# Row sums by PE with squares by ScalarE, and the features gathered and transposed in another order, in a two-layer recurrent ranking model

## The chip, the cores and the metric

The kernel runs on one core of a Trainium2 chip. The metric is the device time of one execution in microseconds (us). Engines are called as in the profile: PE is TensorE's matmul, PEld its weight load, DVE is VectorE, ACT is ScalarE, POOL is GpSimd, SP is SyncE, which here only issues DMAs. L512 is line 512 of the kernel before.

## What is computed

The batch has 1024 rows. All is float32.

```python
pooled = max(emb_item[past_interactions], axis=1)            # 10 past items
sess = concat([emb_item[past_sess], emb_act[actions]], 2)    # 30 steps, 256 wide
sess = bigru(bigru(sess, layer 0), layer 1)                  # both directions, 64 wide each
pooled_sess = max(sess, axis=1)
emb_concat = concat([e_item, pooled, e_price, e_city, e_last, e_impidx], 1)
s = sum(emb_concat, 1); sum_sq = (s * s)[:, None]
sq_sum = sum(emb_concat * emb_concat, 1)[:, None]
second = 0.5 * (sum_sq - sq_sum)
concat = 15 features of 128: the six above, item * pooled, item * last, pooled_sess, e_lci,
         e_lcimp, e_lii, item * lci, imp * lii, e_cp
h = relu(batchnorm(concat) @ w1.T + b1)                      # 1920 -> 1852
h = concat([cont, h, sum_sq, sq_sum, second, cont * cont, neighbor_prices], 1)
y = sigmoid(relu(batchnorm(h) @ w2.T + b2) @ wout + bout)    # 1920 -> 256 -> 1
```

The GRU step is r = sigmoid(xr + hr), z = sigmoid(xz + hz), n = tanh(xn + r * hn), h = (1 - z) * n + z * h. Batchnorm takes its mean and variance over the 1024 rows.

## The kernel before

Features lie on the 128 partitions and the batch along the columns. A step's 1024 columns are two chunks (c = 0, 1) of 512. An *item* N = 2 S + c is one chunk of one step S; layer 0 has items 0 to 59, layer 1 items 60 to 119. Both directions run together, each on 64 partitions.

**One item.** PE makes the `x_product` (L486 and L490; in layer 0 also L495 and L500 from a one-hot of the actions) and the `h_product` (L512 for r and z, L521 for hn) into PSUM. ACT makes the gates (L703, L706, L707) and the tanh (`new`, L716). DVE makes the rest: `head` (L928, r * hn), then `cell` (L934, L936, L941, and L946 which writes the new h). While the tanh runs, DVE takes the running maximum of layer 1's h (`take_max`, L994) and, in items of the first steps of layer 1, the statistics of the features (L1008). DVE's order for layer 1 is cell of one chunk, then head of the other. h lies in two buffers; in layer 0 SP stores each new h to DRAM (L301, L302), and DVE may write a buffer again only when its store two steps earlier has landed (the wait of L945). Layer 1 loads its x from there.

**PSUM.** There are eight banks of 512 columns. Before, r and z of both chunks are banks 0 to 3, xn banks 4 and 5, hn banks 6 and 7. In the first 14 steps bank 7 takes transposes, both chunks share one hn bank (`own = 0`), and PE waits for the other chunk's `head` ahead of L521 (L517, L518).

**Gathers.** POOL issues every embedding lookup as an indirect DMA of 128 rows (L375), in one written order. First come 15 pairs of session steps (8 lookups per column of ids), in two buffers that PE's transposes free. Then come the past columns 0 to 9 (column 0 straight into a feature's buffer, the others into a ring of four) and five features: item, last item, last clicked item, city, city-platform. DVE folds past columns into their maximum (`past_max`, L954) at written steps: behind the steps in `PAST_AT`, and the last two beside the last items of layer 0. POOL waits for the last pair's transposes before past column 1, and for x products of layer 0 before the first feature (that feature's buffer holds layer 0's x until then).

**Between the layers.** PE waits for all feature gathers and for the last h of layer 0. Then it transposes six features (L576) and looks up four small ones with one-hots (L581), in four pairs of banks in turn; ACT (L765) and DVE (L983) copy them out alternately, the even and the odd ones. DVE copies the odd ones behind the last `past_max`. Then DVE clears `other` and the first h of layer 1, and PE waits for all ten copies before layer 1's first product.

**Sums of rows.** When the copies are done POOL makes four product features (L429), and then the sums that `s` and `sq_sum` need, over six features:

```python
link(G.tensor_tensor(acc[:, 0, :], XH[:, x0, :], XH[:, x1, :], ALU.add))
link(G.tensor_tensor(acc[:, 1, :], XH[:, x0, :], XH[:, x0, :], ALU.mult))
link(G.tensor_tensor(sq, XH[:, x1, :], XH[:, x1, :], ALU.mult))
for x in REFERENCE_TILES[2:6]:
    link(G.tensor_tensor(acc[:, 1, :], acc[:, 1, :], sq, ALU.add))
    link(G.tensor_tensor(acc[:, 0, :], acc[:, 0, :], XH[:, x, :], ALU.add))
    link(G.tensor_tensor(sq, XH[:, x, :], XH[:, x, :], ALU.mult))
```

With one last add they are 16 operations of 128x1024. In the dense stage, behind the products of the fourth feature, PE sums `acc` over partitions with a column of ones (L663), and ACT and DVE place the three rows in `other`. POOL waits for the features' statistics before it normalises them and splits them in a high and a low part (L450 to L453), beside the later items of layer 1.

**Dense stage.** Fifteen tiles of the first dense layer (L611, three products for each of 11 features; L603 and L617 for the four small ones) alternate with the second dense layer (L641).

Of the kernel before, what the change touches and what calls it, by code (L numbers as in the profile page):

```python
# [5 lines left out]
ALU = mybir.AluOpType  # L6
# [7 lines left out]
P = 128  # L14
H = 64
T = 30
B = 1024
BT = B // P
C = 2
# [4 lines left out]
PAST_AT = (16, 17, 18, 21, 23, 25, 27)  # L24
# [19 lines left out]
EARLY = 8  # L44
ROWS = 128
# [6 lines left out]
def rec_kernel(nc, d, out):  # L52
# [5 lines left out]
    with ctx:  # L58
# [105 lines left out]
        acc = work[:, 8 * B:10 * B].rearrange("p (k b) -> p k b", k=2)  # L164
        sq = E[:, 0].rearrange("p t e -> p (t e)")
# [12 lines left out]
        sum2 = h1[0:1, 0, :]  # L178
# [42 lines left out]
        s_acc = sem("row_sums_accumulated")  # L221
# [149 lines left out]
        def _(pool):  # L371
# [15 lines left out]
            pool.wait_ge(s_t, PAIRS * 4)  # L387

# [23 lines left out]
            for k in range(8, NPAST):  # L412
                past_column(k)
# [10 lines left out]

            pool.wait_ge(s_fe[0], 5)
# [6 lines left out]
            x0, x1 = REFERENCE_TILES[0:2]  # L432
            link(G.tensor_tensor(acc[:, 0, :], XH[:, x0, :], XH[:, x1, :], ALU.add))
            link(G.tensor_tensor(acc[:, 1, :], XH[:, x0, :], XH[:, x0, :], ALU.mult))
            link(G.tensor_tensor(sq, XH[:, x1, :], XH[:, x1, :], ALU.mult))
            for x in REFERENCE_TILES[2:6]:
                link(G.tensor_tensor(acc[:, 1, :], acc[:, 1, :], sq, ALU.add))
                link(G.tensor_tensor(acc[:, 0, :], acc[:, 0, :], XH[:, x, :], ALU.add))
                link(G.tensor_tensor(sq, XH[:, x, :], XH[:, x, :], ALU.mult))
# [18 lines left out]
        def _(pe):  # L458
# [107 lines left out]
            pe.wait_ge(s_h, 2 * T + 2)  # L566
            for k, (slot, x) in enumerate(FEATURES):
                if k >= 4:
                    pe.wait_ge(s_fe[k % 2], (k - 4) // 2 + 1)
                if slot == G_POOL and k < 6:  # L570
                    pe.wait_ge(s_fpool, NPAST)
                for half in range(2):
                    bank = ps[:, 2 * (k % 4) + half, :]
# [11 lines left out]
            for k in range(2):  # L585
                pe.wait_ge(s_fe[k], 5)
# [10 lines left out]
            def table_product(par, w_w1, w_m1e, bank=None):  # L597

                bank = 4 + 2 * par if bank is None else bank
# [7 lines left out]
            def feature_products(par, half, k):  # L607

                bank, cols = ps[:, 4 + 2 * par + half, :], slice(half * CW, (half + 1) * CW)
# [4 lines left out]
            def onehot_products(par, half):  # L614

                for part_k in range(3):
                    last = nc.tensor.matmul(ps[:, 4 + 2 * par + half, :], tab[:, par, part_k, :],  # L617
# [17 lines left out]
            def dense2(n, start=False, stop=False):  # L635

                pe.wait_ge(s_ylo, n + 1)
                for w, x in ((w2_lo, y_hi), (w2_hi, y_lo), (w2_hi, y_hi)):
                    for m2 in range(2):
                        for half in range(2):  # L640
                            last = nc.tensor.matmul(ps[:, 2 * m2 + half, :], w[:, m2 * P:(m2 + 1) * P],  # L641
# [6 lines left out]
            table_product(0, 16, 2, 6)  # L648

            pe.wait_ge(s_lo, 1)  # L650
            for k in range(FD):
# [597 lines left out]
```

## Time and profile before

| | us |
|---|---|
| median of 3 runs | 1155.96 (1155.34 to 1158.81) |
| the profiled execution | 1155.07 |
| its span, first to last instruction | 1153.1 |
| busy: PE, DVE, POOL, ACT | 983.8, 680.4, 469.3, 446.4 |
| layer 0 ends, layer 1's first product | 500.2, 511.4 |

The profile is of one execution. Its span leaves out some 2 us around the first and the last instruction. Times in the rows are us from the span's start unless marked ns. In a row of the order of time come start, duration, engine, line, operation, what is written and read with its size, how many instructions, and in brackets how long the engine had been idle before and what ended that. Rows of several instructions give the time from the first one's start to the last one's end.

### The profile page before, as it was taken

How to read it: one execution, taken by the hardware profiler on the slowest of the kernel's cores; microseconds unless marked ns; L12 is line 12 of the kernel's file. 1: busy time of each engine (PE TensorE's matmuls, PEld its weight loads, DVE VectorE, ACT ScalarE, POOL GpSimd, SP SyncE). 2: the span in 40 equal slices, each digit the busy share in tenths (PEclk: the TensorE clock that was granted, in tenths of full speed). 3: DMA queues.
4: the chain of work that ended last, by engine and by line, in shares of the span. 5: the costliest groups of instructions: out<-in, count | busy, mean ns of one | idle time of the engine just before them, and what ended most of it. 6: DMA issues, size and time to landing. Idle time of an engine off the chain costs nothing.

```text
span 1153.1 us, 14120 instructions
## 1 busy us (share of the span) xinstructions
PE 983.8 (85%) x4955; PEld 442.2 (38%) x4970; DVE 680.4 (59%) x1101; ACT 446.4 (39%) x644; POOL 469.3 (41%) x414
## 2 busy tenths in 40 slices
PE   1777777777689998966799986899799999999996
PEld 0222222222222332331122221222267777777773
DVE  4333244342247776769999999988864433434341
ACT  0334244343245554533356663565631212121122
POOL 6777777777754777749500059400000000000000
PEclk9987789897889999988899999999999999999998
DMA  5999997789996799862233322233302121212110
GB/s 103 71 103 71 69 96 107 75 101 62 63 70 135 84 103 108 128 116 76 73 110 111 121 97 98 85 110 112 120 27 78 39 77 39 77 39 77 39 44 0
DMA packets 35419, 95.55 MB, mean 83 GB/s; under 512 B 11630, under 2 KB 14762, under 8 KB 35372
## 3 DMA queue, kind: packets, MB, share of 16 engines
q0 software_dynamic: 11520, 23.62, 31.8%
q1 hardware_dynamic: 23852, 71.28, 17.8%
q8 instruction: 32, 0.52, 0.2%
q14 instruction: 15, 0.12, 0.0%
HBM read 78.88 MB, written 15.86 MB: 82 GB/s over the span
## 4 chain that ended last, share of the span: by engine, by line
PE 41%; POOL 24%; issue 14%; DVE 13%; DMA 5%; ACT 1%; DVEq 1%; ACTq 0%
POOL work L375 20%; PE ps L611 20%; PE ps L486 5%; DMA work<-in_emb_item,ids_ok 5%; POOL E L375 4%; PE ps L641 4%; DVE work L941 3%; PE ps L512 3%; DVE work L928 3%; DVE work L936 3%; PE ps L490 2%; PE ps L521 2%; DVE XH L994 2%; DVE st L1008 2%; PE ps L617 2%
## 5 line engine op out<-in xcount | busy, mean ns | idle before, releaser
L375 POOL DMA_INDIRECT work<-in_emb_item,ids_ok x312 | 310.5, 995 | 108.1 <-issue 93.6
L512 PE MATMUL ps<-h,wh 64*64 64x512 f32 x960 | 137.4, 620 | 33.4 <-DVE h L946 33.4
L486 PE MATMUL ps<-work,wx 128*64 128x512 f32 x608 | 157.5, 641 | 1.6 <-DVE XH L983 1.6
L928 DVE SCALAR_TENSOR_TENSOR work<-ps,bhh,XH 128x512 f32<-128x512 f32 x60 | 45.0, 750 | 164.3 <-PE ps L521 164.3
L611 PE MATMUL ps<-x_hi,w_lo 128*128 128x512 f32 x330 | 131.4, 398 | 2.1 <-DVE w_lo L1051 2.1
L611 PE MATMUL ps<-x_hi,w_hi 128*128 128x512 f32 x330 | 129.2, 391 | 0.0
L611 PE MATMUL ps<-x_lo,w_hi 128*128 128x512 f32 x330 | 129.1, 391 | 0.0
L521 PE MATMUL ps<-h,wh 64*64 64x512 f32 x480 | 125.1, 599 | 0.0
L471 PE MATMUL ps<-ident,work 128*128 128x128 f32 x240 | 46.9, 327 | 86.8 <-DMA work<-in_emb_item,ids_ok 73.5
L828 ACT ACTIVATE h<-ps,b 128x512 f32<-128x512 f32 x30 | 20.5, 687 | 185.2 <-PE ps L617 150.7
L716 ACT ACTIVATE work<-work,bih 128x512 f32<-128x512 f32 x60 | 43.4, 723 | 109.3 <-DVE work L934 109.3
L934 DVE TENSOR_TENSOR work<-work,ps 128x512 f32<-128x512 f32 x120 | 82.3, 686 | 3.8
L941 DVE SCALAR_TENSOR_TENSOR XH<-XH 128x512 f32<-128x512 f32 x60 | 41.5, 692 | 67.9 <-ACT XH L716 67.6
L486 PEld LDWEIGHTS ps<-work,wx 128*64 128x64 f32 x608 | 38.9, 143 | 108.6 <-issue 105.8
L490 PE MATMUL ps<-work,wx 128*64 128x512 f32 x304 | 80.3, 607 | 0.0
L471 PEld LDWEIGHTS ps<-ident,work 128*128 128x128 f32 x240 | 29.9, 161 | 126.3 <-DMA work<-in_emb_item,ids_ok 100.6
L1058 DVE BATCH_NORM_STATS2 st<-h 128x6 f32<-128x512 f32 x30 | 20.7, 692 | 85.8 <-ACT h L828 84.1
L611 PEld LDWEIGHTS ps<-x_hi,w_lo 128*128 128x128 f32 x330 | 62.4, 189 | 18.7 <-issue 3.6
L611 PEld LDWEIGHTS ps<-x_hi,w_hi 128*128 128x128 f32 x330 | 62.4, 189 | 13.4
L611 PEld LDWEIGHTS ps<-x_lo,w_hi 128*128 128x128 f32 x330 | 62.4, 189 | 12.6
L512 PEld LDWEIGHTS ps<-h,wh 64*64 64x64 f32 x960 | 31.6, 133 | 92.5 <-DVE h L946 55.1
L486 PE MATMUL ps<-XH,wx 128*64 128x512 f32 x192 | 64.7, 706 | 0.0
(182 smaller groups left out, 1541.9 us busy)
## 6 DMA issues: line engine op xcount, KB each, us to landing
work<-layer_h_T SPq DMA_DIRECT2D x60, 512.0 KB, 4.0
layer_h_T<-h SPq DMA_DIRECT2D x60, 256.0 KB
w1r<-in_w SPq DMA_DIRECT2D x16, 960.0 KB, 4.8
work<-in_emb_item,ids_ok POOLq DMA_INDIRECT x312, 8.3
act_rows<-small_ids SPq DMA_DIRECT2D x30, 128.0 KB, 9.4
w2r<-in_w SPq DMA_DIRECT2D x17, 128.0 KB, 2.2
E<-in_emb_item,ids_ok POOLq DMA_INDIRECT x32
wx<-in_wih SPq DMA_DIRECT2D x2, 192.0 KB
```

What stands on the lines that cost most here:

```text
L375: pool.indirect_dma_start(dst, None, table, bass.IndirectOffsetOnAxis(ap=idx.bitcast(U32), axis=0)).then_inc(done, 16)
L471: last = nc.tensor.transpose(ps_t[:, k * P:(k + 1) * P], ring[:, par, f, 4 * half + k, :], ident[:])
L486: nc.tensor.matmul(ps_rz[bank][rows, c, :], wx[l][:, f, gate, :], x[f][:, cols], start=True, stop=False, skip_group_check=True)
L490: last = nc.tensor.matmul(ps_xn[f * H:(f + 1) * H, c, :], wx[l][:, f, 2, :], x[f][:, cols], start=True, stop=(l == 1), skip_group_check=True)
L512: last = nc.tensor.matmul(ps_rz[bank][rows, c, :], wh[l][f * H:(f + 1) * H, 0, gate * H:(gate + 1) * H], h[f * H:(f + 1) * H, old, c, :], ...
L521: last = nc.tensor.matmul(ps_hn(c, own)[rows, :], wh[l][rows, 1, rows], h[rows, old, c, :], start=True, stop=True, skip_group_check=True)
L611: nc.tensor.matmul(bank, w[:, par, k, :], x[:, k, cols], start=(k == 0 and w is w_lo), stop=False, skip_group_check=True)
L641: last = nc.tensor.matmul(ps[:, 2 * m2 + half, :], w[:, m2 * P:(m2 + 1) * P], x[:, half * CW:(half + 1) * CW], start=(start and w is w2_lo ...
L716: nc.scalar.activation(n[l][:, c, :], t_buf[:, c, :], ACT.Tanh, bias=bih[:, l, 2:3]).then_inc(s_n, 1)
L928: V.scalar_tensor_tensor(t_buf[:, c, :], ps_hn(c, own), bhh[:, l, 2:3], r[l][:, c, :], ALU.add, ALU.mult)\
L934: V.tensor_tensor(t_buf[:, c, :], t_buf[:, c, :], ps_xn[:, c, :], ALU.add).then_inc(s_t2, 1)
L941: V.scalar_tensor_tensor(n[l][:, c, :], z[l][:, c, :], 1.0, n[l][:, c, :], ALU.subtract, ALU.mult)\
```

## The change

The sums leave POOL. ACT squares the six features by halves, one half in each of the first 12 items of layer 1, between the tanh and the next gates. PE sums the features and the squares over partitions with a column of ones in six later items of layer 1, four products for each feature, each at its own 32 columns of the array, all into bank 7, which keeps the sums until ACT reads them in the dense stage. To free bank 7, PSUM is laid out by chunk (r, z, xn, hn of chunk 0 in banks 0 to 3, of chunk 1 in banks 4 to 7), and in layer 1 both chunks share bank 3 for hn, with the wait for the other chunk's `head`. The dense stage swaps its banks: tiles in 0 to 3, the second dense layer in 4 to 7.

The city-platform feature is gathered before POOL's wait for the last transposes, four past columns instead of three stand before the wait for x products, and city comes last. `PAST_AT` has eight steps, 18 to 27, and one maximum is left behind the last h. The first four features are transposed as soon as the gates of item 58 are done, into chunk 0's banks. Layer 1 starts from the other h buffer; DVE clears it in halves, the first inside item 59. POOL clears `other`.

```diff
-PAST_AT = (16, 17, 18, 21, 23, 25, 27)
+PAST_AT = (18, 19, 20, 21, 22, 23, 25, 27)
+SUMMED = 6
+SUMS_FROM = 2 * T + 13
...
-        ps_rz, ps_xn = (ps[:, 0:2, :], ps[:, 2:4, :]), ps[:, 4:6, :]
+        of_chunk = ps[:].rearrange("p (c k) n -> p c k n", c=C)
+        ps_rz, ps_xn = (of_chunk[:, :, 0, :], of_chunk[:, :, 1, :]), of_chunk[:, :, 2, :]
...
-            return ps[:, 6 + c * own, :]
+            return of_chunk[:, c * own, 3, :]
...
-            pool.wait_ge(s_t, PAIRS * 4)
...
-            for k in range(1, 4):
+            feature(G_CP, "emb_cp")
+            pool.wait_ge(s_t, PAIRS * 4)
+            for k in range(1, 5):
                 past_column(k)
             pool.wait_ge(s_px, 2 + 2 * (PAIRS + 4))
             feature(G_ITEM, "emb_item")
-            past_column(4)
+            past_column(5)
+            past_column(6)
             feature(G_LAST, "emb_item")
-            past_column(5)
+            past_column(7)
             feature(G_LCI, "emb_item")
-            past_column(6)
+            past_column(8)
+            past_column(9)
             feature(G_CITY, "emb_city")
-            past_column(7)
-            feature(G_CP, "emb_cp")
-            for k in range(8, NPAST):
-                past_column(k)
...
+            pool.wait_ge(s_px, 2 + 2 * T)
+            G.memset(other[:], 0.0).then_inc(s_c2, 1)
...
-            x0, x1 = REFERENCE_TILES[0:2]
-            link(G.tensor_tensor(acc[:, 0, :], XH[:, x0, :], XH[:, x1, :], ALU.add))
...
-            G.tensor_tensor(acc[:, 1, :], acc[:, 1, :], sq, ALU.add).then_inc(s_acc, 1)
...
             pool.wait_ge(s_fx, 6)
+            pool.wait_ge(s_rows, 1)
...
-            pe.wait_ge(s_h, 2 * T + 2)
+            pe.wait_ge(s_t2, 2 * T + 1)
+            pe.wait_ge(s_z, 2 * T + 1)
             for k, (slot, x) in enumerate(FEATURES):
-                if k >= 4:
-                    pe.wait_ge(s_fe[k % 2], (k - 4) // 2 + 1)
+                if k == 4:
+                    pe.wait_ge(s_h, 2 * T + 2)
+                if FEATURE_AFTER[k] is not None:
+                    pe.wait_ge(s_fe[k % 2], FEATURE_AFTER[k] // 2 + 1)
...
+            def row_sums(k):
+                pe.wait_ge(s_sq, 2 * k + 2)
+                for q, src in enumerate((XH[:, REFERENCE_TILES[k], 0:CW], XH[:, REFERENCE_TILES[k], CW:B],
+                                         squares[k][:, 0:CW], squares[k][:, CW:B])):
+                    last = nc.tensor.matmul(ps[32 * q:32 * q + 1, 7, :], ones[:], src, start=(k == 0),
+                                            stop=(k == SUMMED - 1), tile_position=(0, 32 * q), skip_group_check=True)
+                if k == SUMMED - 1:
+                    last.then_inc(s_rows, 1)
...
                 for c in range(C):
+                    if S == T:
+                        for k in range(2):
+                            pe.wait_ge(s_fe[k], 4 + c)
                     x_product(1, c, S * 2 + c, (xs[:, u, 0, :], xs[:, u, 1, :]), u)
-                    h_product(1, c, S * 2 + c, 1, u)
+                    if SUMS_FROM <= S * 2 + c < SUMS_FROM + SUMMED:
+                        row_sums(S * 2 + c - SUMS_FROM)
+                    h_product(1, c, S * 2 + c, 0, 1 - u)
...
-                if k == 3:
-                    pe.wait_ge(s_acc, 1)
-                    for j in range(2):
-                        for half in range(2):
-                            last = nc.tensor.matmul(ps[0:1, 2 * j + half, :], ones[:],
-                                                    acc[:, j, half * CW:(half + 1) * CW], start=True, stop=True)
-                    last.then_inc(s_rows, 1)
...
+            pe.wait_ge(s_sum, 4)
             dense1(1, 1, 32, 4, between=lambda: dense2(1, start=True))
...
             gates(1, 0, 2 * T)
-            chain_steps(1, T // 2, STATS_END)
+            act.wait_ge(s_fe[1], 5)
+            for N in range(2 * T, 2 * T + 2 * SUMMED):
+                new(1, N % 2, N)
+                k, half = (N - 2 * T) // 2, slice(N % 2 * CW, (N % 2 + 1) * CW)
+                nc.scalar.activation(squares[k][:, half], XH[:, REFERENCE_TILES[k], half], ACT.Square).then_inc(s_sq, 1)
+                gates(1, 1 - N % 2, N + 1)
+            chain_steps(1, T // 2 + SUMMED // 2, STATS_END)
...
+            def zero_first():
+                dve.wait_ge(s_hs[0], 16 * T + 1)
+                V.memset(h[:, 1, 0, :], 0.0)
             for N in range(N_LAST - 3, N_LAST + 1):
                 cell(0, N % 2, N, N // 2 % 2, 32 * (N // 4) + 1,
-                     (lambda: build_onehot(T - 1)) if N == N_LAST - 3 else None)
+                     {N_LAST - 3: lambda: build_onehot(T - 1), N_LAST: zero_first}.get(N))
...
-                if N == N_LAST - 2:
-                    past_max(NPAST - 2)
+            V.memset(h[:, 1, 1, :], 0.0).then_inc(s_h, 2)
             past_max(NPAST - 1)
...
-            V.memset(other[:], 0.0).then_inc(s_c2, 1)
-            for i in range(2):
-                dve.wait_ge(s_hs[i], 16 * T + 1)
-            V.memset(h[:, 0], 0.0).then_inc(s_h, 2)
...
+            V.tensor_copy(sq_row, other[R_SQ:R_SQ + 1, :]).then_inc(s_sum, 1)
...
+FEATURE_BANK = (0, 2, 0, 2, 4, 6, 0, 2, 4, 6)
+FEATURE_AFTER = (None, None, 0, 1, None, None, 2, 3, 4, 5)
```

## Rows read from the trace of the kernel before

**Rows 1.** Busy time of each engine in two stretches of layer 1's start.
```profile
500.00:560.00 60.00, 42.93 (x220) 16.76 (x222) 52.66 (x39) 20.63 (x28) 47.34 (x20) 0.87 0.31 102
560.00:600.00 40.00, 38.85 (x202) 10.75 (x200) 39.42 (x61) 21.27 (x32) 2.63 (x1) 0.99 0.29 102
```
Its columns are the stretch, its length, PE, PEld, DVE, ACT and POOL busy (instructions), granted clock, DMA share, GB/s.

**Rows 2.** Order of time in layer 1, beside POOL's sums.
```profile
524.61 1.09 PE L512 MATMUL ps<-h,wh 64*64 64x512 f32 x8 [1.20 <-DVE h L946]
...
547.46 2.85 DVE L994 TENSOR_TENSOR XH<-XH,h 128x512 f32<-128x512 f32 x1
...
559.95 2.68 POOL L440 TENSOR_TENSOR work<-work,E 128x1024 f32<-128x1024 f32 x1
...
563.96 1.09 PE L512 MATMUL ps<-h,wh 64*64 64x512 f32 x8 [1.15 <-DVE h L946]
```

**Rows 3.** Order of time in layer 1, just behind POOL's sums.
```profile
565.81 0.68 DVE L994 TENSOR_TENSOR XH<-XH,h 128x512 f32<-128x512 f32 x1
...
568.55 1.09 PE L512 MATMUL ps<-h,wh 64*64 64x512 f32 x8
...
572.84 0.74 DVE L928 SCALAR_TENSOR_TENSOR work<-ps,bhh,work 128x512 f32<-128x512 f32 x1
...
574.05 1.02 PE L521 MATMUL ps<-h,wh 64*64 64x512 f32 x4
...
574.34 0.72 ACT L716 ACTIVATE work<-work,bih 128x512 f32<-128x512 f32 x1 [1.81 <-DVE work L934]
```

**Rows 4.** POOL in order of time: after its two waits, and its last gather.
```profile
330.75 0.94 POOL L375 DMA_INDIRECT work<-in_emb_item,ids_ok  x1 [8.96 <-PE ps L471]
...
375.85 1.44 POOL L375 DMA_INDIRECT E<-in_emb_item,ids_ok  x1 [12.09 <-PE ps L500]
...
496.03 1.32 POOL L375 DMA_INDIRECT work<-in_emb_item,ids_ok  x1 [0.31 <-issue]
```

**Rows 5.** DVE in order of time, late in layer 0.
```profile
432.30 0.75 DVE L928 SCALAR_TENSOR_TENSOR work<-ps,bhh,XH 128x512 f32<-128x512 f32 x1 [1.23 <-PE ps L521]
...
442.28 0.75 DVE L928 SCALAR_TENSOR_TENSOR work<-ps,bhh,XH 128x512 f32<-128x512 f32 x1 [1.24 <-PE ps L521]
...
450.44 0.69 DVE L946 TENSOR_TENSOR h<-work,XH 128x512 f32<-128x512 f32 x1 [5.05 <-DMA layer_h_T<-h]
...
463.19 0.74 DVE L928 SCALAR_TENSOR_TENSOR work<-ps,bhh,XH 128x512 f32<-128x512 f32 x1
...
492.43 1.22 DVE L954 TENSOR_TENSOR E<-E,work 128x1024 f32<-128x1024 f32 x1 [5.95 <-DMA work<-in_emb_item,ids_ok]
```

**Rows 6.** Order of time between the layers.
```profile
496.45 0.74 DVE L928 SCALAR_TENSOR_TENSOR work<-ps,bhh,XH 128x512 f32<-128x512 f32 x1
...
499.51 0.69 DVE L946 TENSOR_TENSOR h<-work,XH 128x512 f32<-128x512 f32 x1
...
500.35 6.74 PE L576 MATMUL ps<-ident,E 128*128 128x128 f32 x48 [9.75 <-DVE h L946]
...
507.12 1.23 DVE L983 COPY XH<-ps 128x1024 f32<-128x1024 f32 x1 [0.52 <-PE ps L576]
...
511.43 1.94 PE L486 MATMUL ps<-work,wx 128*64 128x512 f32 x8 [1.56 <-DVE XH L983]
511.48 9.76 POOL L429 TENSOR_TENSOR XH<-XH 128x1024 f32<-128x1024 f32 x4 [14.14 <-DVE XH L983]
```

**Rows 7.** Order of time in the first tile of the dense stage.
```profile
841.21 3.59 PE L663 MATMUL ps<-work,ones 128*1 128x512 f32 x8
844.74 0.50 PE L611 MATMUL ps<-x_hi,w_lo 128*128 128x512 f32 x1
...
847.68 0.42 PE L603 MATMUL ps<-w1r,emb_n 128*32 128x128 f32 x8
```

**Rows 8.** ACT in order of time, around the square roots of the statistics.
```profile
674.46 1.06 ACT L774 ACTIVATE other<-other 20x1024 f32<-20x1024 f32 x1
...
675.53 1.28 ACT L777 ACT_TABLE_LOAD   x1
```

More of the change, by code:

```diff
@@ L162, in rec_kernel @@
         r, z, n = ([tiles[k].rearrange("p (c b) -> p c b", c=C) for tiles in gate_tiles] for k in range(3))
-        acc = work[:, 8 * B:10 * B].rearrange("p (k b) -> p k b", k=2)
-        sq = E[:, 0].rearrange("p t e -> p (t e)")
+        squares = [E[:, k].rearrange("p t e -> p (t e)") for k in range(6)]
         t_buf = work[:, 12 * B:13 * B].rearrange("p (c b) -> p c b", c=C)
@@ L572, in _ @@
                 for half in range(2):
-                    bank = ps[:, 2 * (k % 4) + half, :]
+                    bank = ps[:, FEATURE_BANK[k] + half, :]
                     if k < 6:
@@ L607, in feature_products @@
             def feature_products(par, half, k):
-                bank, cols = ps[:, 4 + 2 * par + half, :], slice(half * CW, (half + 1) * CW)
+                bank, cols = ps[:, 2 * par + half, :], slice(half * CW, (half + 1) * CW)
                 for w, x in ((w_lo, x_hi), (w_hi, x_lo), (w_hi, x_hi)):
@@ L616, in onehot_products @@
                 for part_k in range(3):
-                    last = nc.tensor.matmul(ps[:, 4 + 2 * par + half, :], tab[:, par, part_k, :],
+                    last = nc.tensor.matmul(ps[:, 2 * par + half, :], tab[:, par, part_k, :],
                                             feat_oh[:, half * CW:(half + 1) * CW], start=False, stop=(part_k == 2),
@@ L640, in dense2 @@
                         for half in range(2):
-                            last = nc.tensor.matmul(ps[:, 2 * m2 + half, :], w[:, m2 * P:(m2 + 1) * P],
+                            last = nc.tensor.matmul(ps[:, 4 + 2 * m2 + half, :], w[:, m2 * P:(m2 + 1) * P],
                                                     x[:, half * CW:(half + 1) * CW], start=(start and w is w2_lo),
@@ L685, in _ @@
                 for m in range(2):
-                    last = nc.tensor.matmul(ps[0:1, 4 + half, :], wout[:, m:m + 1], h2[:, m, half * CW:(half + 1) * CW],
+                    last = nc.tensor.matmul(ps[0:1, half, :], wout[:, m:m + 1], h2[:, m, half * CW:(half + 1) * CW],
                                             start=(m == 0), stop=(m == 1))
@@ L805, in _ @@
             act.wait_ge(s_rows, 1)
-            nc.scalar.activation(sum2, ps[0:1, 0:2, :].rearrange("p a b -> p (a b)"), ACT.Square).then_inc(s_sum, 1)
-            nc.scalar.activation(other[R_SQ:R_SQ + 1, :], ps[0:1, 2:4, :].rearrange("p a b -> p (a b)"), ACT.Copy)\
-                .then_inc(s_sum, 1)
+            for half in range(2):
+                cols = slice(half * CW, (half + 1) * CW)
+                nc.scalar.activation(sum2[:, cols], ps[32 * half:32 * half + 1, 7, :], ACT.Square).then_inc(s_sum, 1)
+                nc.scalar.activation(other[R_SQ:R_SQ + 1, cols], ps[64 + 32 * half:65 + 32 * half, 7, :], ACT.Copy)\
+                    .then_inc(s_sum, 1)
             def deviation(par, w_bn):
@@ L827, in relu1 @@
                     act.sem_inc(s_tick_act, 1)
-                    nc.scalar.activation(h1[:, par, half * CW:(half + 1) * CW], ps[:, 4 + 2 * par + half, :], ACT.Relu,
+                    nc.scalar.activation(h1[:, par, half * CW:(half + 1) * CW], ps[:, 2 * par + half, :], ACT.Relu,
                                          bias=b1[:, bass.ds(m, 1)]).then_inc(s_m1e, 1)
@@ L844, in _ @@
                 for half in range(2):
-                    nc.scalar.activation(h2[:, m, half * CW:(half + 1) * CW], ps[:, 2 * m + half, :], ACT.Relu,
+                    nc.scalar.activation(h2[:, m, half * CW:(half + 1) * CW], ps[:, 4 + 2 * m + half, :], ACT.Relu,
                                          bias=b2[:, m:m + 1]).then_inc(s_m2e, 1)
             act.wait_ge(s_y, 1)
-            nc.scalar.activation(y, ps[0:1, 4:6, :].rearrange("p a b -> p (a b)"), ACT.Sigmoid, bias=bout[:])\
+            nc.scalar.activation(y, ps[0:1, 0:2, :].rearrange("p a b -> p (a b)"), ACT.Sigmoid, bias=bout[:])\
                 .then_inc(s_ye, 1)
@@ L922, in build_onehot, with head @@
                     .then_inc(s_oh, 1)
-            def head(l, c, N, own=1):
+            def head(l, c, N, own=None):
+                own = 1 - l if own is None else own
                 dve.wait_ge(s_r, N + 1)
@@ L1086, in tables @@
                     dve.wait_ge(s_m1, w_m1)
-                src = ps[:, 4 + 2 * par if bank is None else bank, 0:P]
+                src = ps[:, 2 * par if bank is None else bank, 0:P]
                 step(1, V.tensor_copy(tab[:, par, 0, :], src))
@@ L1120, in _ @@
             tables(1, 1, None)
-            dve.wait_ge(s_sum, 2)
+            dve.wait_ge(s_sum, 4)
             V.tensor_copy(other[R_SUM2:R_SUM2 + 1, :], sum2).then_inc(s_sum, 1)
-            V.tensor_tensor(other[R_SECOND:R_SECOND + 1, :], sum2, ps[0:1, 2:4, :].rearrange("p a b -> p (a b)"),
-                            ALU.subtract).then_inc(s_sum, 1)
-            dve.wait_ge(s_sum, 4)
+            V.tensor_copy(sq_row, other[R_SQ:R_SQ + 1, :]).then_inc(s_sum, 1)
+            dve.wait_ge(s_sum, 6)
+            V.tensor_tensor(other[R_SECOND:R_SECOND + 1, :], sum2, sq_row, ALU.subtract).then_inc(s_sum, 1)
+            dve.wait_ge(s_sum, 7)
             V.tensor_scalar(other[R_SECOND:R_SECOND + 1, :], other[R_SECOND:R_SECOND + 1, :], 0.5, None, ALU.mult)\
                 .then_inc(s_sum, 1)
-            dve.wait_ge(s_sum, 5)
+            dve.wait_ge(s_sum, 8)
             dve.wait_ge(s_c2, 2)
```

36 lines of the change are left out of this document (14 added, 22 removed).

## The prediction, made before the change was run

> **What bounds the kernel now.** I read the table of stages first, then the order of time around layer 1's start, then POOL's and DVE's own rows in layer 0, and last the rows of the dense stage.
>
> Layer 1's start is slow. Between 500 and 560 us DVE is busy 52.66 of 60 us while POOL is busy 47.34 and PE only 42.93; in the next 40 us, with POOL all but idle, DVE and PE are both nearly full, 39.42 and 38.85 of 40 [rows 1]. The order of time shows what DVE did there: while POOL adds up rows and squares (L433 to L440), a 128x512 maximum takes 2.85 us [rows 2]; after POOL's last one it takes 0.68 [rows 3]. An item (one half batch of one time step) then takes PE 568.55 - 563.96 = 4.59 us [rows 2, 3], but four items, from the h product at 524.61 to that at 563.96, took 39.35 us [rows 2].
>
> The end of layer 0 is set by gathers. POOL stood still 8.96 us until 330.75 and 12.09 us until 375.85, waiting for PE to free buffers; its last gather was issued at 496.03 [rows 4]. Until 442.28 DVE's heads come 9.98 us per two items, that is 4.99 per item, at PE's pace. Then h has to wait 5.05 us for an old h to be stored, and at 492.43 the maximum over a past column has waited 5.95 us for its gather [rows 5]. Layer 0 ends with h at 499.51 + 0.69 = 500.20; the features follow, and layer 1 begins at 511.43, 11.23 us later [rows 6].
>
> In the dense stage the row sums stand in PE's way: L663 at 841.21, and the next product of features at 844.74 [rows 7].
>
> **The change part by part.** The sum is made against the profiled execution, 1155.07 us.
>
> *POOL's sums go.* The 16 adds and squares leave POOL; the four products of L429 (9.76 us) stay [rows 6]. The four items then go at PE's pace, 4 x 4.59 = 18.4 instead of 39.35: 21.0 us less. DVE can follow, since it did in the stretch after [rows 1]. Ahead of them, from layer 1's first product to the h product at 524.61, are 13.2 us [rows 2, 6]. The POOL products will now begin some 1.2 us behind that start, as they wait for the last feature, so they end at 1.2 + 9.8 = 11.0; h and its hand-over add 0.9: 11.9, so 1.3 less (0 to 2).
>
> *Squares on ACT.* 12 squares of 128x512, each between a tanh and the next r gate. A tanh of that size takes 0.72, and ACT idles 1.81 us in an item [rows 3]; DVE uses r only at its next head, so 0. Without that cover it would be 12 x 0.72 = 8.6. ACT's new wait for the last feature stands behind the first gates of layer 1, when that feature is out.
>
> *Row sums on PE.* Six items (the 14th to the 19th of layer 1) get four products with `ones` between the x and h products. PE sets the pace there, so their whole length counts. Today four of them one after another take 844.74 - 841.21 = 3.53, or 0.88 each [rows 7]. Now each has its own 32 columns of the array. The nearest row is L603, also 32 columns at four places: its eight instructions last 0.42 in all for a quarter of the columns [rows 7], which is less than half of what one after another would be. So an item costs from 0.88 (all at once) to 3.53 (in turn); I take 1.1, nearest to L603 less its fixed part, and 6 x 1.1 = 6.6 (5.3 to 21.2).
>
> *The dense stage* loses L663 from PE's path: 3.5 less. DVE's low part of the second weights no longer waits for it. The sums now come from ACT in four half rows and need one more DVE copy; PE waits for ACT's four before the second tile, where bank 7 is written. Between L663's old place and that tile lie the products of seven features, so I cost it at 0; without that cover the four would cost up to 4 x 0.72 = 2.9, by the tanh of as many columns [rows 3].
>
> *One hn bank in layer 1.* PE now waits, before the hn product, for the head of the item before; behind it stand that product and the next x product. The head at 572.84 ends at 573.58, the hn product starts at 574.05 [rows 3]: 0.47 to spare. Later DVE runs further ahead. I take 0.3 for all (0 to 3).
>
> *Features beside the last items.* Now all wait for the last h. After: four of the six transposes need only the last-but-one item's gates. One feature's eight transposes take 6.74 / 6 = 1.12, a DVE copy 1.23 [rows 6], a past maximum 1.22 [rows 5]. From the last h: half a memset 0.5, the last past maximum 1.2, copies 1 and 3 with the transposes between them 3.8, the transposes of 5 about 0.9 behind, copies 5 and 7 2.5, hand-over 0.3: 9.2 until the first item of layer 1, which need not wait for copy 9. So 11.23 - 9.2 = 2.0 less (0 to 3.5). The load of layer 1's first x needs the last store and its own trip; today that chain is done before the features are, and it becomes about equally late. In the last item DVE also waits for the store of step 28; behind that wait stands the last h. It was issued a step, some 10 us, earlier, so 0 (to 3).
>
> *The gathers.* The city-platform gathers fill POOL's first wait, and one more past column the second. 88 gathers stand behind 375.85 now and took 496.03 + 1.32 - 375.85 = 121.5, 1.38 each; 72 will, so the last is issued near 376 + 99 = 475, 22 us earlier, and past 8 and 9 are there when DVE wants them. At PE's pace the last head would come 9 items after 442.28 [rows 5], at 487.2, and the last h 500.20 - 496.45 = 3.75 later [rows 6]: 490.9, 9.3 us earlier than now. But the stream of gathers, which today starts afresh at 375.85 and makes the first store late 70 us later [rows 4, 5], will now run without a gap from 332 on. The late stores will start near 400 and can last to 475. Today three items took 463.19 - 442.28 = 20.91 instead of 14.97 in such a stretch, 28% lost [rows 5]. I take a tenth of the 65 us from 410 to 475, as longer steps store less in the same time and a late step can be made up behind it: 6.5 (bounds 0, and 28% of 83, 23.2). That leaves 2.8 less (9.3 less to 13.9 more).
>
> *Others.* The clearing of `other` moves to POOL, behind the last x product of layer 0 and behind its last gather; SP's small loads wait for it and come no later than now. Zeroing h moves ahead of the features, counted above. The other bank numbers move no work.
>
> Sum: -21.0 - 1.3 + 6.6 - 3.5 + 0.3 - 2.0 - 2.8 = -23.7: 1131.4. The median of the runs shown is 0.9 above the profiled execution. I say 1131.
>
> **The rivals.**
> - *No late stores.* Then the 6.5 go: 1125. For it: fast steps until 442 with POOL issuing all the while. Against it: the 5.05 us wait [rows 5]. The Trainium skill ("DMA: Bandwidth & Descriptors", Queues, rings and completion order) has each DMA engine go round between its queues packet by packet; by that a store would not stand behind the gathers' whole backlog, and this rival would hold.
> - *Row sums in turn.* If the four places do not overlap, 6 x 3.53 instead of 6.6, 14.6 more: 1146. Against it L603 [rows 7]; for it that the weights are one column wide.
> - *Table loads.* If Square is not in the table that holds sigmoid and tanh, each of 12 squares brings a load before and after. A load takes 1.28 [rows 8], so ACT needs 0.72 + 2.57 = 3.3 in 1.81 us of idle time [rows 3]: 1.5 over, times 12, 18 more: 1149. In the trace a square follows the square root with no load between, and the sigmoid after it has one [rows 8]; that does not show Square beside the sigmoid. The Trainium skill ("ScalarE: Activation LUTs", Table sets: the hidden batching unit) has functions loaded in sets, and a load at each change of set; by that rule this rival holds if Square lies in another set than sigmoid, and the load of 1.28 in the trace is what it states.
> - *The sums are not the whole cause.* If half of those 39 us came from the statistics beside them, 10 us less is gained: 1141. Against it, the statistics go on after 564 at 0.68 us a maximum [rows 3].
> - *Slower: stores late all the way.* If all 11 steps behind 375.85 ran at the pace of the worst stretch, 20.91 for three items or 13.9 per step, layer 0 would end 11 x 3.96 = 43.6 after 490.9, 34 us later than now, and the sum gives 1155 + 34 - 21 = 1168. It decides from 9.98 + (9.3 + 20.9) / 11 = 12.7 us per step. Against it: only a part of the stream ran so.
>
> **How the numbers follow.** 0.53 for my sum (1127 to 1137), 0.20 for no late stores, 0.10 for row sums in turn, 0.08 for the sums as half the cause, 0.05 for table loads, 0.04 for the slower one. The range, 1121 to 1147, holds the first four and leaves out the last two. A measurement of this kernel tells from no change what is over about 0.3%, 3.5 us. All but the last case are faster, the table loads only by 0.6%; some of the last two may land near zero: faster 0.95, same 0.015, slower 0.035.
>
> **What would show it.** Right: h products of layer 1 4.59 apart from the third or fourth on; maxima at 0.7 us as soon as POOL's four products are done; some 1.1 us between x and h products at six items; POOL's last gather near 475; layer 0's last h near 497 and layer 1's start 9 us behind; no L663 gap near 841. Wrong: DVE waiting for stores of h in many steps between 400 and 480, table loads around the squares, row sums 3.5 us long, or PE waiting for heads.

## The result, and the profile after

The changed kernel takes 1152.2 us (median of 20 runs, 1144.6 to 1158.8), the kernel before 1155.95 (20 runs, 1152.1 to 1158.8): ratio 0.9969, 95% interval 0.9954 to 0.9984. So 0.3% faster, where 1131 us had been predicted. The profiled execution took 1151.28, its span is 1149.3 against 1153.1. Line numbers below are those of the changed kernel: L960 writes h, L509 and L518 are the h products, L483 and L487 the x products, L435 POOL's four products of features, L590 the row sums, L968 the past maxima.

The first product of layer 1 divides the span into two parts that went opposite ways. From there to the end the kernel before took 1153.1 - 511.43 = 641.7 us, the changed one 1149.3 - 527.69 = 621.6: 20.1 less. Up to there it takes 527.69 - 511.43 = 16.3 more.

**The later part** did as the change meant. The stages (columns as in [rows 1]):
```profile
500.00:560.00 60.00, 55.37 (x322) 20.80 (x318) 49.23 (x67) 32.68 (x48) 10.72 (x5) 0.97 0.36 114
560.00:600.00 40.00, 40.00 (x216) 10.77 (x216) 38.85 (x62) 26.93 (x42) 0.00 (x0) 1.00 0.31 106
```
POOL's 47.34 us of [rows 1] are 10.72, and PE is busy 55.37 of 60 us instead of 42.93. In order of time, from layer 1's first product on, and at a row sum:
```profile
527.69 1.94 PE L483 MATMUL ps<-work,wx 128*64 128x512 f32 x8 [0.58 <-ACT XH L769]
...
535.01 1.09 PE L509 MATMUL ps<-h,wh 64*64 64x512 f32 x8
...
539.82 1.09 PE L509 MATMUL ps<-h,wh 64*64 64x512 f32 x8 [0.16 <-DVE h L960]
...
558.18 1.09 PE L509 MATMUL ps<-h,wh 64*64 64x512 f32 x8
...
590.32 0.60 PE L590 MATMUL ps<-XH,ones 128*1 128x512 f32 x2
590.33 0.60 PE L590 MATMUL ps<-E,ones 128*1 128x512 f32 x2
590.74 0.60 PE L590 MATMUL ps<-XH,ones 128*1 128x512 f32 x2
590.76 0.60 PE L590 MATMUL ps<-E,ones 128*1 128x512 f32 x2
...
591.28 1.09 PE L509 MATMUL ps<-h,wh 64*64 64x512 f32 x8
...
596.84 1.09 PE L509 MATMUL ps<-h,wh 64*64 64x512 f32 x8
```
Four items now take 558.18 - 539.82 = 18.36 us where those of [rows 2] took 39.35. The four places of the row sums overlap: two pairs 0.42 us apart, and from the x products' end the next h product comes 0.97 us later than in an item without them (items 596.84 - 591.28 = 5.56 apart instead of 4.59).

ACT's 12 squares (in the view by lines: busy us in all, mean ns, idle time before them) stand in ACT's idle time, and ACT has five table loads, as many as before:
```profile
L776 ACT ACTIVATE E<-XH 128x512 f32<-128x512 f32 x12 | 7.4, 614 | 0.0
```

**The earlier part** lost. Between the layers, in order of time (PE, and DVE's last h):
```profile
513.01 1.96 PE L576 MATMUL ps<-ident,E 128*128 128x128 f32 x16
516.39 0.69 DVE L960 TENSOR_TENSOR h<-work,XH 128x512 f32<-128x512 f32 x1
516.39 1.09 PE L576 MATMUL ps<-ident,E 128*128 128x128 f32 x8 [1.42 <-ACT XH L769]
519.89 4.44 PE L576 MATMUL ps<-ident,E 128*128 128x128 f32 x24 [2.40 <-DVE XH L1001]
524.26 2.85 PE L581 MATMUL ps<-feat_oh,emb_tab 32*128 32x512 bf16 x24
```
The features do begin ahead of the last h, and layer 1 begins 527.69 - 517.08 = 10.61 us behind it, against 11.23 [rows 6]. But that last h ends at 517.08 instead of 500.20: 16.9 us later. What DVE waited for between 376 and 520 us (us in total, times, longest), and three of those waits in order of time, with a PE row between them:
```profile
DVE h L960 <- DMA layer_h_T<-h: 36.0, 6, 11.0
```
```profile
464.57 0.69 DVE L960 TENSOR_TENSOR h<-work,XH 128x512 f32<-128x512 f32 x1 [11.04 <-DMA layer_h_T<-h]
...
482.44 0.69 DVE L960 TENSOR_TENSOR h<-work,XH 128x512 f32<-128x512 f32 x1 [9.38 <-DMA layer_h_T<-h]
...
483.18 1.99 PE L509 MATMUL ps<-h,wh 64*64 64x512 f32 x8 [6.05 <-DVE h L960]
...
493.12 0.69 DVE L960 TENSOR_TENSOR h<-work,XH 128x512 f32<-128x512 f32 x1 [3.07 <-DMA layer_h_T<-h]
```
A new h overwrites the one of two steps ago, and has to wait until that is stored. In the same stretch the kernel before had two such waits, 6.7 us in all ([rows 5] shows the longer one); now there are six. PE's clock is not the cause, it follows: after idling 6.05 us behind the 9.38 us wait, PE took 1.99 us for an h product that takes 1.22 at 495.88, and its mean granted clock from 480 to 490 us is 0.66 (1.00 in the kernel before), part of it at the lower of the two levels, 1.2 GHz. That cost little here, as the next h still waited 3.07 us for a store. POOL meanwhile had been done with its gathers for long, as predicted, and idled for 36 us:
```profile
474.48 0.94 POOL L381 DMA_INDIRECT E<-in_emb_city,ids_ok  x1 [0.30 <-issue]
511.45 0.95 POOL L430 MEMSET other<- 128x1024 f32 x1 [36.02 <-PE ps L497]
```

**What the DMA queues did from 400 to 476 us** is in the DMA view of that stretch (queue q0 carries the gathers, q1 what SP issues; packets, MB, share of 16 engines; of the issues the last number is the median time to landing). Before:
```profile
q0 software_dynamic: 1801, 3.69, 77.3%
q1 hardware_dynamic: 1408, 4.46, 16.4%
...
work<-in_emb_item,ids_ok POOLq DMA_INDIRECT x25
E<-in_emb_item,ids_ok POOLq DMA_INDIRECT x15
E<-in_emb_city,ids_ok POOLq DMA_INDIRECT x8
E<-in_emb_cp,ids_ok POOLq DMA_INDIRECT x8
```
And after:
```profile
q0 software_dynamic: 1478, 3.04, 84.3%
q1 hardware_dynamic: 1057, 3.36, 11.1%
...
layer_h_T<-h SPq DMA_DIRECT2D x12, 256.0 KB, 19.4
act_rows<-small_ids SPq DMA_DIRECT2D x6, 128.0 KB, 22.1
work<-in_emb_item,ids_ok POOLq DMA_INDIRECT x32, 17.1
E<-in_emb_item,ids_ok POOLq DMA_INDIRECT x16
E<-in_emb_city,ids_ok POOLq DMA_INDIRECT x8
```
POOL issues 56 gathers in both. One is 128 rows of 512 bytes, 0.0655 MB, so before 3.69 / 0.0655 = 56 landed, after only 46, although the gathers' queue took more of the engines' time. A packet of q0 took 0.843 x 16 x 76 / 1478 = 0.69 us after (a mean: by the trace half of the packets carry 4096 bytes, the other half 4), so a gather of 1478 / 46.4 = 32 packets takes 32 x 0.69 / 16 = 1.38 us of all 16 engines, while POOL issues one every 76 / 56 = 1.36: that alone fills the engines, and SP's loads and stores come on top. Not all gathers are so long. Where the last ones, the city column's, are fetched, at 486 to 490 us, the DMA view of the changed kernel has
```profile
q0 software_dynamic: 185, 0.37, 46.7%
```
which is 0.467 x 16 x 4 / 185 = 0.16 us per packet, 0.32 per gather. The kernel before had the 16 gathers of the two small tables, city and city-platform, in the middle of the stream; the change put one column ahead of the stream and one behind it, and 16 long gathers into their place. If all 16 are as short as the last ones here, that is an estimated 16 x (1.38 - 0.32) = 17 us more of all the engines' time, in a stretch where they were busy for 94% already (77.3 + 16.4 + 0.4). The experiments test this.

Being short is not a matter of the column alone. From 338 to 350 us POOL issues ten gathers of past columns in both kernels; the queue shows, before and then after:
```profile
q0 software_dynamic: 238, 0.48, 82.0%
```
```profile
q0 software_dynamic: 435, 0.90, 70.5%
```
That is 0.82 x 16 x 12 / 238 = 0.66 us per packet before and 0.31 after. Past column 1 is in both, behind past column 0 before and behind city-platform after. Counted off in the queue's order, 256 packets for a column, it took 0.63 us per packet before and 0.27 after, with the same ids, and 0.59 in the run below that moves only city-platform away; and in the kernel before, past 7 and past 8 behind the two small tables took 0.29 and 0.34. So item gathers next to those of another table were shorter too, and the 17 us give only the size of the exchange. Why this is so was not tested.

### The profile page after: what moved, and what is told of

It is laid out like the page before. It is cut to its first block, busy times and chain, and to the rows that moved or that the text cites. A ratio compares the mean times of both kernels' runs of the same rounds, so it can differ in the third digit from the quotient of the medians.

```text
span 1149.3 us, 14181 instructions
## 1 busy us (share of the span) xinstructions
PE 985.6 (86%) x4995; PEld 442.1 (38%) x5010; DVE 658.2 (57%) x1102; ACT 453.2 (39%) x658; POOL 428.5 (37%) x399
## 4 chain that ended last, share of the span: by engine, by line
PE 56%; POOL 18%; DMA 9%; issue 9%; DVE 5%; ACT 2%; DVEq 0%; SPq 0%; ACTq 0%
PE ps L623 20%; POOL work L381 18%; PE ps L483 11%; DMA layer_h_T<-h 6%; PE ps L509 6%; PE ps L518 5%; PE ps L487 5%; PE ps L653 4%; DMA work<-in_emb_item,ids_ok 3%; PE ps L629 2%; DVE work L950 1%; DVE work L942 1%; DVE work L955 1%; PE ps L492 1%; DVE h L960 1%
## 5 line engine op out<-in xcount | busy, mean ns | idle before, releaser
L509 PE MATMUL ps<-h,wh 64*64 64x512 f32 x960 | 137.9, 625 | 35.1 <-DVE h L960 35.1
L483 PE MATMUL ps<-work,wx 128*64 128x512 f32 x608 | 152.4, 623 | 0.6 <-ACT XH L769 0.6
L518 PE MATMUL ps<-h,wh 64*64 64x512 f32 x480 | 125.7, 602 | 0.0
L487 PE MATMUL ps<-work,wx 128*64 128x512 f32 x304 | 78.5, 595 | 0.0
L483 PEld LDWEIGHTS ps<-work,wx 128*64 128x64 f32 x608 | 38.1, 140 | 104.1 <-issue 103.1
L509 PEld LDWEIGHTS ps<-h,wh 64*64 64x64 f32 x960 | 31.1, 134 | 95.4 <-DVE h L960 53.9
L483 PE MATMUL ps<-XH,wx 128*64 128x512 f32 x192 | 66.0, 722 | 0.1
```

Source lines behind the costliest of these rows:

```text
L483: nc.tensor.matmul(ps_rz[bank][rows, c, :], wx[l][:, f, gate, :], x[f][:, cols], start=True, stop=False, skip_group_check=True)
L487: last = nc.tensor.matmul(ps_xn[f * H:(f + 1) * H, c, :], wx[l][:, f, 2, :], x[f][:, cols], start=True, stop=(l == 1), skip_group_check=True)
L509: last = nc.tensor.matmul(ps_rz[bank][rows, c, :], wh[l][f * H:(f + 1) * H, 0, gate * H:(gate + 1) * H], h[f * H:(f + 1) * H, old, c, :], ...
L518: last = nc.tensor.matmul(ps_hn(c, own)[rows, :], wh[l][rows, 1, rows], h[rows, old, c, :], start=True, stop=True, skip_group_check=True)
```

## The experiments

Times are medians of four runs each, set against runs of the kernel before on the same chip (1154.7 to 1156.4).

**The gathers' order undone, and done alone.**
```
-PAST_AT = (18, 19, 20, 21, 22, 23, 25, 27)
+PAST_AT = (16, 17, 18, 21, 23, 25, 27)
...
-            feature(G_CP, "emb_cp")
-            pool.wait_ge(s_t, PAIRS * 4)
-            for k in range(1, 5):
+            for k in range(1, 4):
...
```
and the rest of that block as before the change, with the eighth past maximum beside the last items; in the second kernel the same edit the other way round, on the kernel before.

> The changed kernel with the old order of the gathers, the old places of the past maxima (one of them beside the last items again), and nothing else undone. Theory (the gathers without gaps make the h stores late, and the two h buffers make VectorE wait for them): layer 0's last h comes at about 500 again instead of 517, the wait of the h writes for layer_h_T falls from 36 us to below 10, and the time is 1152 - 17 = about 1135 us (1131 to 1139). Rival (the regrouped accumulation banks or the new feature boundary slow layer 0's end, and the gathers only look guilty): the last h stays at about 517 and the time at 1150 to 1154 us.

> The kernel before with only the new order of the gathers and the new places of the past maxima. Theory (late stores from the gathers without gaps): layer 0 ends 15 to 18 us later than before and the time is about 1156 + 17 = 1173 us (1168 to 1177). Rival (something else of the change delays layer 0): 1153 to 1158 us.

The first took 1137.5 us, ratio 0.9847 (0.9819 to 0.9875), the second 1173.9, ratio 1.0164 (1.0129 to 1.0199). The theory holds in both directions: the order of the gathers costs 14 us in the changed kernel (0.9969 less 0.9847) and 19 in the kernel before, and the rest of the change is worth 18 (1 less 0.9847). DVE's waits from 332 to 525 us, first and second:
```profile
DVE h L962 <- DMA layer_h_T<-h: 7.5, 3, 5.4
DVE E L970 <- DMA work<-in_emb_item,ids_ok: 6.2, 3, 3.6
```
```profile
DVE h L944 <- DMA layer_h_T<-h: 38.4, 6, 9.7
```
The last h of the first ends at 499.3. It gives 3 us back at the boundary, since the last past column is fetched last again (DVE waits 3.65 us for it behind the last h): layer 1 begins 14.3 us behind that h.

**Different rows instead of one.** Most ids are drawn from up to 500,000 and the item table has 62,500 rows, so the limit sends most gathers to its last row.
```
-... 0.0, float(v - 1), ALU.max, ALU.min)
+... 0.125, float(v - 1), ALU.mult, ALU.min)
```


> The changed kernel with every id multiplied by 0.125 before the limit to the table's last row, so that the gathers fetch many different rows where most of them fetched the last row of the item table; it computes other rows than the reference. Theory that the stores are late because each gather of one and the same row is slow: the DMA share of the stretch 400 to 476 falls from 0.96 to below 0.7, the waits for layer_h_T to below 5 us, and the time is 1130 us or less; if the earlier part of layer 0 is held up by the same gathers, far less. Theory that a gather costs the queues the same whatever its row: 1149 to 1155 us, with the same DMA share.

> The kernel before with every id multiplied by 0.125 ahead of the limit, so that its gathers fetch different rows (other rows than the reference), as in the changed kernel with spread rows, which took 1115 us. Theory that the prediction's other terms hold and only the late stores were mis-sized: without late stores the change is worth 24 to 31 us, so this takes 1139 to 1146 us. Rival that the sums' stall or another term is worth less than predicted: 1133 us or less. Rival that the old order gains more from the short gathers: 1150 us or more.

The changed kernel so took 1115.0, ratio 0.9640 (0.9610 to 0.9670), the kernel before 1131.9, ratio 0.9787 (0.9767 to 0.9808). With as many gathers in the same order, the queue is all but free and a store lands in 3.3 us instead of 19.4:
```profile
q0 software_dynamic: 1764, 3.61, 17.8%
...
layer_h_T<-h SPq DMA_DIRECT2D x14, 256.0 KB, 3.3
```
A packet takes 0.178 x 16 x 76 / 1764 = 0.12 us. So the long gathers make the stores late, and not the number of gathers or their gaplessness alone. The second expectation missed from below: between these two the change is worth 16.9 us, not 24 to 31, and 1131.9 lies in the range of the rival by which a term is worth less than predicted. What is worth less is layer 0 and the boundary. Neither kernel has a wait for stores left; layer 0's last h ends at 475.8 before and 477.2 after. I had put the gain of 9.3 us in layer 0 into that range, but with fast gathers the kernel before has nothing to gain there, and layer 1 begins 15.7 us behind the last h instead of 12.0: the city gathers are now the last, issued at 477.74, and PE's next feature starts at 481.75. Without layer 0 and the boundary the two differ by 641.4 - 622.0 = 19.4, near the 20.1 above.

**Another single row.** The changed kernel with a lower limit:
```
-... 0.0, float(v - 1), ALU.max, ALU.min)
+... 0.0, float(min(v - 1, 40000)), ALU.max, ALU.min)
```

> The changed kernel with item ids limited to row 40000 instead of the table's last row 62499, so that the long gathers still fetch one row, but another one (other rows than the reference). The city gathers, of which most fetch one row as well, were short, so it is open whether one row as such makes a gather long, or that row's place. Theory one row as such: 0.65 to 0.75 us per packet of the gathers' queue in the stretch 400 to 476, and 1148 to 1157 us. Theory of that row's place: 0.1 to 0.2 us per packet and 1112 to 1125 us, as with spread rows.

It took 1197.1 us, ratio 1.0360 (1.0340 to 1.0379):
```profile
q0 software_dynamic: 1353, 2.77, 70.3%
```
That is 0.63 us per packet, just under the expected 0.65 to 0.75: item gathers of mostly one row are long with either row, so it is not that row's place. My time was too low because I had not seen that the columns with ids up to 62,500, which were spread, now also send over a third of their rows to the one row. Most of the loss does arise ahead of this stretch, where the session columns are: POOL's first gather of past column 1 goes out at 366.14 us instead of 332.57. One row as such is not enough for a long gather, though: past column 1 was short behind city-platform, and the city gathers are short although most of their ids are limited to one row of their table too. Why stays open.

**A rest, or short gathers in between?** With POOL's second wait two steps longer (and, not shown, the past maxima 5 to 8 later to match), or only the city column moved, or only the city-platform column:
```
-            pool.wait_ge(s_px, 2 + 2 * (PAIRS + 4))
+            pool.wait_ge(s_px, 2 + 2 * (PAIRS + 6))
```
```
             past_column(6)
+            feature(G_CITY, "emb_city")
             feature(G_LAST, "emb_item")
...
             past_column(9)
-            feature(G_CITY, "emb_city")
```
```
-            feature(G_CP, "emb_cp")
             pool.wait_ge(s_t, PAIRS * 4)
...
             past_column(7)
+            feature(G_CP, "emb_cp")
```


> The changed kernel with its own order of the gathers, but POOL's wait ahead of the last-items' block reaches two steps further, so that POOL rests some 20 us in the middle and the last gather goes out at about 495 instead of 475; the past maxima 5 to 8 stand later to match. Theory that the missing rests of POOL let the DMA queues fall behind: layer 0's last h at about 500, waits for layer_h_T below 12 us, time 1135 to 1142 us. Rival that the order of the columns does it (the columns of the small tables, whose rows differ, no longer stand between those that fetch one row): waits for layer_h_T above 20 us, time 1145 us or more.

> The changed kernel with only the eight gathers of the city column moved from the end to behind past column 6; no rest for POOL. Theory of the order: those gathers are short, the queues catch up in the middle, waits for layer_h_T fall from 36 us by 10 us or more, time 1138 to 1145 us. Theory of the rests alone: 1148 to 1156 us.

> The changed kernel with the eight city-platform gathers alone put back behind past column 7, where they were before, so that POOL again rests about 9 us ahead of past column 1, and the city column last as in the change. Theory that short gathers between the long ones, or a rest, let the stores through: waits for layer_h_T below 26 us, 1139 to 1147 us. Rival that only the city column's place matters: 1149 to 1155 us.

The rest gave 1146.4, ratio 0.9911 (0.9890 to 0.9932): more than its theory allowed, and in the time range of its rival, the order of the columns. (That rival takes the rows of the small tables to differ; by the ids, 88% of the city column's rows are the table's last one.) Its rows:
```profile
DVE h L960 <- DMA layer_h_T<-h: 12.9, 4, 5.2
DVE h L989 <- DMA layer_h_T<-h: 7.1, 1, 7.1
DVE E L968 <- DMA work<-in_emb_item,ids_ok: 5.6, 1, 5.6
```
```profile
511.60 4.54 PE L576 MATMUL ps<-ident,E 128*128 128x128 f32 x24 [18.23 <-DMA E<-in_emb_city,ids_ok]
```
The waits for stores fell to 20.0 us, at the rival's edge (above 20; the theory had below 12), and the end of layer 0 came late in two ways: the city gathers stood behind the backlog, so that PE could not begin the features before 511.60, and DVE's last h ended at 512.5, behind the waits of 7.1 us for a store and 5.6 us for a past column. A rest moves the load and removes none.

Eight city gathers in the middle gave 1141.4, ratio 0.9856 (0.9834 to 0.9878), as the theory of the order had it: 11 thousandths or 13 us less than the changed kernel by the ratios, from one moved column. By the estimate above it takes 8 x 1.06 = 8.5 us of load out of the stretch. Its waits:
```profile
DVE E L968 <- DMA work<-in_emb_item,ids_ok: 11.9, 2, 7.5
...
DVE h L960 <- DMA layer_h_T<-h: 4.6, 2, 3.4
```
City-platform in the middle is inconclusive: median 1143.9, but runs from 1139.1 to 1153.5. Three lie in the theory's range; the profiled one, the longest, lies in the rival's, with 36.0 us of waits for stores as in the changed kernel.

**More room for late stores.** Four h buffers from the 23rd step on, in the changed kernel, with the old order, and with the city column in the middle and the maxima 7 and 8 later; that last order also with two buffers.
```
+            if S < FOUR or S % 4 < 2:
+                return h[:, (S + 1) % 2]
+            return xs[:, 1, S % 4 - 2, :].rearrange("p (c b) -> p c b", c=C)
```
```
-PAST_AT = (18, 19, 20, 21, 22, 23, 25, 27)
+PAST_AT = (18, 19, 20, 21, 22, 23, 27)
...
+                if N == N_LAST - 2:
+                    past_max(NPAST - 2)
```


> The changed kernel with four h buffers instead of two from the 23rd step of layer 0 on, in room that is free by then, so that a store has three steps to land instead of one. Theory (the two buffers turn a store latency of about 20 us into a stall): the DVE waits for layer_h_T fall from 36 us to below 4, layer 0's last h comes at 491 to 496, and the time is 1152 - 21 to 26 = 1126 to 1131 us. Rival (the queues are simply full, so that the input rows or the gathers come late instead): the wait appears at the input rows or at the past maxima, the last h stays later than 508, and the time is 1143 us or more.

> The changed kernel with the old order of the gathers and past maxima and four h buffers from the 23rd step on: both remedies. If the h stores are all that is late: the 7 to 8 us of waits left with the old order go too, and the time is 1127 to 1133 us, below both kernels and below either remedy alone (1137 and 1136). Rival, that what is left is the queues' load itself: the wait passes to the gathered columns at the past maxima or to the input rows, and the time stays at 1135 to 1138 us.

> The changed kernel with the city gathers behind past column 6 and the past maxima 7 and 8 later, two h buffers as ever. City alone gave 1141 us with 12 us of waits at two past maxima. Theory that the wait moves on: the stores' waits grow again, 1137 to 1142 us. Rival that the maxima's wait is simply saved: 1129 to 1134 us.

> The changed kernel with the city gathers behind past column 6, the past maxima 7 and 8 later, and four h buffers from the 23rd step on: the three mildest remedies together, looking for the best version. Theory that the gathers of one row fill the queues to about 0.95 and every remedy only moves the wait: 1131 to 1138 us, near the 1136 to 1138 of each remedy alone. Rival that the waits at the past maxima and at the h stores were the only ones left: layer 0's last h before 496 us, 1125 to 1130 us.

In that order: 1136.2, ratio 0.9820 (0.9789 to 0.9851); 1137.6, 0.9833 (0.9815 to 0.9852); 1136.3, 0.9845 (0.9814 to 0.9876); 1131.2, 0.9800 (0.9775 to 0.9824). Four buffers alone saved 17 us by the ratios, between what theory and rival said, and the rest of the wait went where the rival had it, to the input rows:
```profile
DVE onehot L958 <- DMA act_rows<-small_ids: 11.1, 2, 6.8
DVE h L986 <- DMA layer_h_T<-h: 6.6, 1, 6.6
```
With the old order it went to the past maxima, and two remedies were worth no more than one (its waits for the old gathers at the maxima, then for stores):
```profile
DVE E L1001 <- DMA work<-in_emb_item,ids_ok: 11.3, 4, 4.9
...
DVE h L988 <- DMA layer_h_T<-h: 0.8, 1, 0.8
```
With later maxima and two buffers the stores' waits grew from 4.6 to 16.4 us, as the theory said; the time, 1 thousandth lower, is within the noise of the run before and lies between the ranges of theory and rival. All three together reach 1131.2, the best version that was run: 2.0% below the kernel before, 1.7% below the changed one by the ratios. There the stretch from 400 to 476 still has a DMA share of 0.96, but PE is busy in it from end to end; the waits that are left, 6.2 and 2.6 us for stores, come behind it.

## Why the prediction was wrong

The step that failed is the term for late stores in *The gathers*: "a tenth of the 65 us from 410 to 475 [...] 6.5". Layer 0's last h was put at 490.9 + 6.5, near 497; it ended at 517.1, 26.2 us behind PE's pace. The upper bound, 23.2, was passed too. The whole step, -2.8 in the sum, is +14 to +19 by the two kernels that undo it or do it alone.

The mechanism was named: a stream without a gap makes stores late, and DVE waits. What it would cost was taken from three slow items of the kernel before (28% lost), cut to a tenth because longer steps store less, and not from the load. The step counted when POOL could issue (1.38 us per gather, last at 475: right, 474.48) but not how long the engines take to fetch, and it took all gathers as alike, though the DMA view of before shows a lighter stretch where the small tables stand among them: an estimated 0.64 us per packet from 430 to 454 us, 0.34 from 455 to 490. Moving city-platform ahead, to "fill POOL's first wait", looked free on POOL; on the DMA engines it exchanged short work for long in a stretch that was at 0.94.

The last line of the sum also drops the 0.9 us that it names: 1131.4 and 0.9 are 1132.3. The other steps, by the trace:
- *POOL's sums go*: -21.0 predicted, 39.35 - 18.36 = 21.0 measured; ahead of them 539.82 - 527.69 = 12.1 instead of 13.2, -1.1 for -1.3.
- *Row sums on PE*: 6.6 predicted, 6 x 0.97 = 5.8 measured; the rival that has them in turn is out. So is that of table loads, by ACT's rows, and that the sums are not the whole cause, by the 18.36 us. The Trainium skill ("ScalarE: Activation LUTs", Table sets: the hidden batching unit) has cheap functions in every set; by the unchanged five table loads the trace agrees, if Square is one of them. That section's example has about 2.7 us for a load; the loads here took 1.28 [rows 8], and the measurement decides.
- *The dense stage* and the shared hn bank: -3.2 predicted; of the 20.1 us less behind layer 1's first product 20.1 - 21.0 - 1.1 + 5.8 leave 3.8 for them and all else. Behind L663's old place nothing was won or lost: from the first product with the small tables, below and at 847.68 before [rows 7], to the end it is 305.6 us here and 305.4 before. So the 3.8 lie ahead of it, and L663's own 3.5 would nearly make them up; the shared hn bank by itself was not measured.
```profile
843.75 0.43 PE L615 MATMUL ps<-w1r,emb_n 128*32 128x128 f32 x8
```
- *Features beside the last items*: -2.0 predicted, 11.23 - 10.61 = 0.6 measured.
- *Stores late all the way*, the slower rival, was the nearest: it decides from 12.7 us per step, and 11 steps that end 26.2 us late make 9.98 + 26.2 / 11 = 12.4. By its number the table loads' 1149 is nearer to 1152, but that is chance, as no load was added.
- *No late stores* leaned on a rule of the Trainium skill ("DMA: Bandwidth & Descriptors", Queues, rings and completion order), by which an engine takes packets in turn from its queues. Here the measurement differs: a step's two stores are 0.52 MB, some 10 packets per engine at the mean of 3.36 MB / 1057, and each behind one gather packet of 0.69 us would land in an estimated 8 us; 19.4 was measured, about as long as a gather's own 17.1. The estimate takes a packet of the profile for one turn and every engine for an average one; whether that is so, and what else holds the stores, was not settled.

## What to carry to other kernels

When transfers are reordered, add up their time on the DMA engines, column by column, in each stretch, and set it against what share is free there; when the engine that issues them is idle says nothing about that. Where a stretch has no share left, short transfers among long ones can be worth more than a rest of the issuing engine (13 us against 7 here, by the ratios), and a remedy at one buffer can come out again as a wait at another, as most of the remedies here did. A step that "fills a gap" should be read as a swap: what leaves the busy stretch, and what comes in.

## What the runs showed of the hardware

Gathers of which most fetch one and the same row of 512 bytes took 0.63 and 0.69 us per packet, gathers of different rows 0.12: more than five times as long, and 37 us of this kernel's time. That it is not a matter of one place was shown with a second row. It is not a matter of the one row alone either: a past column of mostly one row took 0.63 us per packet behind another such column and 0.27 behind a column of another table, and the city column, also of mostly one row, took 0.16 at the end. This was not explained.
